# Spreading the kept-back matrix additions of a graph kernel unevenly over the two hyperbolic passes and the hop between them

## The chip, the cores and the metric

One core of one Trainium2 chip runs the whole program. The metric is the device time in microseconds from the first to the last instruction of one execution; the median of three executions is compared. TensorE (PE) multiplies matrices, VectorE (DVE) and ScalarE (ACT) do elementwise work, GpSimd (POOL) issues indirect DMAs, and SyncE (SP) issues plain DMAs. Each engine runs its own list of instructions and waits for the others on semaphores.

## The reference, cut to what matters

A graph of 12500 nodes with 64 features and 200000 edges passes through four layers, each followed by a residual and a layer norm.

```python
# layer 0: hyperbolic aggregation, two hops over all edges
for _ in range(2):
    res = relu(logmap(project(mobius_add(expmap(e[tail], p), expmap(rel[type], p))), p) + ricci * 1e-7)  # p = expmap0(e[head])
    e = l2_normalize(mean of res over the edges of each head)
    out = 0.5 * out + e
# layers 1 to 3: six aggregations that are linear in the gathered rows
agg = segment_sum(x[src], dst)      # and the small dense products and gates around it
```

The first layer is nonlinear in each edge, so each edge's row is gathered and worked on. The six later aggregations only need the matrix that counts how many edges run from one node to another. The kernel builds that matrix once in device memory (called mat, float16, in two halves mat_0 and mat_1) and multiplies by it six times.

## The kernel before, in words

The edges are sorted into 1664 tiles of 128 edges, in 52 groups of G = 32 tiles. The program goes through these stages.

**Preparation.** The edges are sorted, their lists and one-hot matrices are stored, and mat is zeroed and then filled by additions. One addition (add_tile, line 736) is an indirect DMA issued by POOL that adds 128 float16 counts to 128 places of mat. The groups are ordered in 13 batches of STREAMS = 4, so that there are 13 x 32 x 4 = 1664 additions. Stream q holds the additions k with k % 4 = q. Before each addition POOL waits for the semaphore added_to[q] until the one before it in the same stream has landed, since two additions in flight could touch the same place. Nine batches are added at once in the preparation (1152 additions). The other four (LATER) are kept back: their addresses and counts lie in two lists inside the room of xs, which nothing else writes until the second hop, and LATE_ADDS = 512 additions are left.

**Two hyperbolic passes (run_pass, m = 0 and 1).** POOL gathers the rows of the tails: gather (lines 751 to 763) issues 32 indirect DMAs for a group into one of two buffers of rows, after a wait for the group's index list (loaded) and for the buffer (rows_free, which DVE gives back two thirds through the group that used it). DVE waits for the gather of its group (hyp_group), then computes the messages (messages, from line 1992). In DVE's list the group's work is interleaved with the additions of the last group's sums (add_half, line 2143). ACT answers four times per group and copies PE's fetched rows of the heads (line 1324). PE fetches the heads of the next group (line 1038) and sums the messages (line 1075). POOL's program in run_pass is: gather group 0, gather group 1, then 50 times (some kept-back additions, one gather). Pass m issues own = 256 of the kept-back additions, five or six ahead of each of the 50 gathers. Behind the last gather POOL waits until all gathers have landed and until this pass's additions have landed, and then arrives at the barrier.

**The barrier (meet).** All five engines add to one counter and wait until all have arrived. There is one at the end of each pass (pass0, pass1) and one at the end of each hop (hop0, hop1).

**The hops.** Between the passes the sums are normalized, the table of rows is rebuilt on DVE, ACT and PE and stored by SP, in 14 stores. POOL has nothing to do in it but to meet. After the second pass the second hop ends layer 0, and xs is loaded anew.

**Six dense passes (run_dense, m = 2 to 7).** SP reads mat in units, PE multiplies. They need mat complete, and that is why POOL waits for all additions in pass 1.

The lines that matter here:

```python
own = LATE_ADDS // 2
for k in range(own * g // LATE_GROUPS, own * (g + 1) // LATE_GROUPS):
    add_late(own * m + k)
gather(m, i + 1, h)
...
pool.wait_ge(added_to[q], (len(AT_ONCE) * G + own * (m + 1) // STREAMS) * 16)
```

Of the kernel before, what the change touches and what calls it, by code (L numbers as in the profile page):

```python
# [35 lines left out]
G = 32  # L36
# [5 lines left out]
GROUPS = 52  # L42
# [33 lines left out]
STREAMS = 4  # L76
BATCHES = GROUPS // STREAMS
LATER = (2, 5, 8, 11)
AT_ONCE = [b for b in range(BATCHES) if b not in LATER]
LATE_ADDS = len(LATER) * G * STREAMS  # L80
LATE_GROUPS = GROUPS - 2
assert BATCHES * STREAMS == GROUPS
HEAVY = 2048
assert E // (HEAVY + 1) <= P
# [54 lines left out]
def build(nc, a, out):  # L139
    ctx = ExitStack()  # L140
    with ctx:
# [3 lines left out]
        def sem(name):  # L145
            return ctx.enter_context(nc.semaphore(name))
# [227 lines left out]
        added_to = [sem(f"added_to_{q}") for q in range(STREAMS)]  # L374
# [33 lines left out]
        def meet(eng, k):  # L408

            eng.drain().then_inc(arrived, 1)  # L410
            eng.wait_ge(arrived, EPB * k)

        def until(eng, s, v):

            if v > 0:
                eng.wait_ge(s, v)
# [18 lines left out]
        for v in [ALONG] * 2 + [AGAINST] * 4:  # L435
            for _ in v.sweeps:
                for _, k0, kn, sources in v.units:
                    transfers = 2 if v is ALONG and k0 + kn > NB else 1
                    unit_ends.append((unit_ends[-RING] if len(unit_ends) >= RING else 0) + 16 * transfers)
# [38 lines left out]
        def edges_of(batch, q):  # L478

            if batch in LATER:  # L480
                return late_to[:, LATER.index(batch), q, :], late_n[:, LATER.index(batch), q, :]
            k = AT_ONCE.index(batch) % 2
            return edge_to[k][q], edge_n[k][q]
# [3 lines left out]
        def _(sp):  # L487
# [112 lines left out]
            def run_dense(m):  # L600

                shape, done = ALONG if m < 4 else AGAINST, units_before(m)

                def load_unit(s, j):

                    (half_, c0, w), (v, k0, kn, _) = shape.sweeps[s], shape.units[j]
                    step, far = done + shape.n * s + j, min(kn, NB - k0) if v is None else kn
                    r, near = step % RING, slice(P * c0, P * c0 + P * w)
                    sp.wait_ge(unit_free, step + 1)
                    if v is None:  # L610
                        sp.dma_start_transpose(ring[r][:, 0:far, 0:w * P], mat[half_][near, P * k0:P * k0 + P * far]).then_inc(unit_here[r], 16)
                    else:
                        sp.dma_start(ring[r][:, 0:kn, 0:w * P], mat[v].rearrange("(k p) c -> p k c", p=P)[:, k0:k0 + kn, near]).then_inc(unit_here[r], 16)
                    if far < kn:
                        sp.dma_start(ring[r][:, far, 0:w * P], heavy_near[half_][:, near]).then_inc(unit_here[r], 16)

                for s in range(len(shape.sweeps)):
                    for j in range(shape.n):
                        load_unit(s, j)
                        if shape.n * s + j == RING - 1:  # L620
                            sp.dma_start(table_lin.rearrange("(b p) c -> p b c", p=P), x3[:, 0:NB, :]).then_inc(x3_stored, 16)
                meet(sp, BN[f"pass{m}"])
# [92 lines left out]
        @block.gpsimd  # L715
        def _(pool):
            pool.wait_ge(filled, GROUPS * 16)
            for i in range(0, GITERS):
                for h in range(2):

                    until(pool, staged, 2 * i + (h + 1))
                    for c in range(HC):
                        pool.indirect_dma_start(  # L723
                            out=payload[:, :], out_offset=bass.IndirectOffsetOnAxis(ap=addr[:, h, c:c + 1], axis=0),
                            in_=stage[:, h, c, :], in_offset=None,
                            bounds_check=TILES * P - 1, oob_is_err=False).then_inc(sent[h], 16)
            for h in range(2):
                pool.wait_ge(sent[h], GITERS * HC * 16)
            pool.wait_ge(zeroed, ZEROED)

            def add_tile(batch, q, t, before_):

                to, n = edges_of(batch, q)
                if before_:
                    pool.wait_ge(added_to[q], before_ * 16)
                pool.indirect_dma_start(  # L736
                    out=mat_flat[q // 2][:, :], out_offset=bass.IndirectOffsetOnAxis(ap=to[:, t:t + 1], axis=0),
                    in_=n[:, t:t + 1], in_offset=None, compute_op=ALU.add,
                    bounds_check=COLS[q // 2] * P * NB * P - 1, oob_is_err=False).then_inc(added_to[q], 16)

            for i, batch in enumerate(AT_ONCE):
                for t in range(G):
                    for q in range(STREAMS):
                        if t == 0:
                            pool.wait_ge(edges_ready, STREAMS * batch + q + 1)
                        add_tile(batch, q, t, G * i + t)
            for q in range(STREAMS):
                pool.wait_ge(added_to[q], len(AT_ONCE) * G * 16)
            meet(pool, BN["prep0"])

            def add_late(k):

                i, t, q = k // (G * STREAMS), k // STREAMS % G, k % STREAMS
                add_tile(LATER[i], q, t, G * (len(AT_ONCE) + i) + t)

            def gather(m, i, h):

                until(pool, loaded[h], 16 * i + ((m + 1) * LOADED + 16))
                until(pool, rows_free, 2 * i + (m * FREE + h + 1))
                for t in range(G):  # L760
                    pool.indirect_dma_start(  # L761
                        out=rows[:, h, t, :], out_offset=None, in_=table_hyp[:, :],
                        in_offset=bass.IndirectOffsetOnAxis(ap=pay[:, h, t, 0:1], axis=0)).then_inc(S["gathered", m][h], 16)

            def run_pass(m):
                gather(m, 0, 0)
                gather(m, 0, 1)
                own = LATE_ADDS // 2
                for i in range(0, ITERS - 1):
                    for h in range(2):  # L770
                        g = 2 * i + h
                        for k in range(own * g // LATE_GROUPS, own * (g + 1) // LATE_GROUPS):
                            add_late(own * m + k)
                        gather(m, i + 1, h)
                for h in range(2):
                    pool.wait_ge(S["gathered", m][h], ITERS * G * 16)
                for q in range(STREAMS):
                    pool.wait_ge(added_to[q], (len(AT_ONCE) * G + own * (m + 1) // STREAMS) * 16)
                meet(pool, BN[f"pass{m}"])

            def run_dense(m):

                pool.wait_ge(x3_stored, 16 * (m - 1))
                far = 1 if m < 4 else 0
                pool.indirect_dma_start(  # L785
                    out=heavy_x3, out_offset=None, in_=table_lin[:, :],
                    in_offset=bass.IndirectOffsetOnAxis(ap=heavy_idx[:, far:far + 1], axis=0)).then_inc(heavy_here, 16)
                pool.wait_ge(heavy_here, 16 * (m - 1))
                meet(pool, BN[f"pass{m}"])

            run_pass(0)
            meet(pool, BN["hop0"])
            run_pass(1)
            meet(pool, BN["hop1"])
            run_dense(2)
            meet(pool, BN["gru0"])
            run_dense(3)
            meet(pool, BN["gru1"])
            for l in range(2):
                run_dense(4 + 2 * l)  # L800
                meet(pool, BN[f"c{l}a"])
                run_dense(5 + 2 * l)
                meet(pool, BN[f"c{l}b"])
# [1651 lines left out]
```

## Time and profile before

| | us |
|---|---|
| median of 3 executions | 17854.44 (17850.36 to 17854.71) |
| profiled execution, its own time | 17935.51 |
| span of the profile | 17933.4 |
| busy POOL, DVE, PE, ACT | 7522.0, 8108.6, 11697.9, 1865.3 |
| pass 0, from its first gather to its last sum | 4734.4 to 7462.5 |
| hop 0, up to the first gather of pass 1 | 7462.5 to 7553.7 |
| pass 1, to its last sum | 7553.7 to 10284.2 |

The profiled execution is one run of the program; it took 81 us longer than the median of the others. The views used below are: the windows (busy time of each engine in a stretch), the waits (who waited for whom), the groups (instructions by line with busy time, mean length in ns and the idle time before them), and the timeline (start, length, engine, line, operation, output and input; in brackets the idle time of the engine before the instruction and what ended it). "issue" means that the engine waited for nothing that the profile shows. POOL's instruction here is the issue of an indirect DMA, and the transfer goes on behind it.

### The profile page before, as it was taken

The numbers are of one execution on the slowest core, as the hardware profiler recorded it, in microseconds if no ns is written. First come the engines' busy times: TensorE is split into PE (matmuls) and PEld (weight loads), VectorE is DVE, ScalarE is ACT, GpSimd is POOL, SyncE is SP. The second block draws the span as 40 slices with busy tenths as digits, with TensorE's granted clock in tenths as the row PEclk, the third lists the DMA queues.
The fourth block names the chain that finished last, engine by engine and source line by source line (L and its number), as shares of the span: only waits on it lengthen the run. The fifth ranks groups of instructions, "written<-read, shape, count | busy, mean of one in ns | idle before, by whom it ended". The sixth has DMA issues, their size and how long they took to land. (4 is left out here: it accounts for less than half of the span.)

```text
span 17933.4 us, 236049 instructions
## 1 busy us (share of the span) xinstructions
PE 11697.9 (65%) x91170; PEld 10290.0 (57%) x91170; DVE 8108.6 (45%) x14652; ACT 1865.3 (10%) x3455; POOL 7522.0 (42%) x6602
## 2 busy tenths in 40 slices
PE   3444377776255655565565556666677979979797
PEld 1222266665255555555555456666666969879697
DVE  7777677777377777677777710020003010010101
ACT  0000022221022222122222100010001000000000
POOL 5777657777777777577777600000000000000000
PEclk6555566666555555555555589989998989989898
DMA  9920166666344444354444499979996969989698
GB/s 341 378 76 2 35 173 168 173 178 158 86 135 139 137 136 137 109 140 138 135 139 135 116 199 237 242 149 238 240 229 217 368 221 369 358 294 366 226 368 300
DMA packets 4230517, 3579.63 MB, mean 200 GB/s; under 512 B 3190029, under 2 KB 3543585, under 8 KB 4135414
## 3 DMA queue, kind: packets, MB, share of 16 engines
q1 hardware_dynamic: 3652213, 3055.65, 55.1%
q0 software_dynamic: 397504, 181.65, 8.3%
q10 hardware_dynamic: 179712, 327.24, 5.4%
q8 instruction: 756, 12.39, 0.3%
q14 instruction: 332, 2.71, 0.0%
HBM read 2223.07 MB, written 682.34 MB: 162 GB/s over the span
## 5 line engine op out<-in xcount | busy, mean ns | idle before, releaser
L761 POOL DMA_INDIRECT room<-table_hyp,pay x3328 | 3233.8, 972 | 1170.0 <-issue 1013.6
L1115 PE MATMUL pair<-room,side 128*128 128x192 bf16 x30694 | 2782.2, 252 | 863.7 <-DMA side<-mat 837.5
L1115 PEld LDWEIGHTS pair<-room,side 128*128 128x128 f16 x30694 | 2589.8, 100 | 1017.9 <-DMA side<-mat 639.6
L1115 PE MATMUL pair<-room,onehot 128*128 128x192 bf16 x31058 | 2766.1, 249 | 493.1 <-DMA onehot<-mat 471.7
L1115 PEld LDWEIGHTS pair<-room,onehot 128*128 128x128 f16 x31058 | 2570.1, 99 | 652.5 <-DMA onehot<-mat 561.2
L1038 PE MATMUL pair<-room,side 128*128 x6656 | 1548.0, 426 | 1988.7 <-DMA side<-head_turned 1982.8
L785 POOL DMA_INDIRECT sc<-table_lin,heavy_idx x6 | 5.7, 946 | 6689.1 <-DMA table_lin<-room 6689.1
L2228 DVE TENSOR_REDUCE acc<-pair 128x128 f32<-128x384 f32 (+1 forms) x314 | 145.3, 525 | 5869.5 <-PE pair L1115 5869.5
L1038 PEld LDWEIGHTS pair<-room,side 128*128 128x128 f32 x6656 | 1448.7, 327 | 2072.7 <-issue 2070.2
L736 POOL DMA_INDIRECT mat<-sc x1152 | 1782.6, 1547 | 784.0 <-issue 298.7
L723 POOL DMA_INDIRECT payload<-room x1600 | 1561.0, 976 | 599.6 <-issue 487.5
L736 POOL DMA_INDIRECT mat<-xs x512 | 938.7, 1833 | 156.1 <-issue 148.1
L1075 PEld LDWEIGHTS pair<-xs,onehot 128*128 128x128 f32 x3328 | 717.7, 332 | 195.5 <-issue 195.5
L1075 PE MATMUL pair<-xs,onehot 128*128 128x64 f32 x3328 | 736.9, 423 | 108.9 <-ACT xs L1355 108.8
L1075 PEld LDWEIGHTS pair<-head,onehot 128*128 128x128 f32 x3328 | 717.7, 332 | 148.1 <-issue 148.1
L1075 PE MATMUL pair<-head,onehot 128*128 128x64 f32 x3328 | 736.9, 423 | 59.4 <-ACT head L1355 59.4
L949 PE MATMUL pair<-pay,side 128*128 128x1 f32 x1664 | 363.0, 352 | 402.4 <-issue 402.4
L949 PEld LDWEIGHTS pair<-pay,side 128*128 128x128 f32 x1664 | 358.8, 332 | 424.1 <-issue 424.1
L1402 ACT COPY onehot<-pair 128x512 f32<-128x512 f32 x56 | 34.1, 609 | 5090.3 <-PE pair L1148 2929.1
L823 PE MATMUL pair<-onehot,notbefore 125*125 125x490 bf16 x320 | 213.8, 668 | 533.5 <-DVE room L1662 533.5
L823 PEld LDWEIGHTS pair<-onehot,notbefore 125*125 125x125 bf16 x320 | 57.5, 180 | 772.7 <-DVE room L1662 772.7
L1915 DVE TENSOR_TENSOR onehot<-sc,pair 128x4096 bf16<-128x4096 f32 x104 | 455.1, 4418 | 52.7 <-PE pair L976 50.9
(445 smaller groups left out, 14689.0 us busy)
## 6 DMA issues: line engine op xcount, KB each, us to landing
mat<-xs SPq DMA_DIRECT2D x208, 1568.0 KB, 33.8
onehot<-mat SPq DMA_DIRECT2D x308, 1024.0 KB, 7.9
side<-mat SPq DMA_DIRECT2D x280, 1024.0 KB, 7.9
onehot<-mat SPq DMA_DIRECT2D x264, 896.0 KB, 7.4
side<-mat SPq DMA_DIRECT2D x240, 896.0 KB, 7.3
side<-head_turned ACTq DMA_DIRECT2D x832, 256.0 KB
onehot<-head_hots SPq DMA_DIRECT2D x208, 1024.0 KB, 4.9
head_turned<-side ACTq DMA_DIRECT2D x416, 256.0 KB
```

Of the source, the lines that this page charges most:

```text
L723: pool.indirect_dma_start(out=payload[:, :], out_offset=bass.IndirectOffsetOnAxis(ap=addr[:, h, c:c + 1], axis=0), in_=stage[:, h, c, :], ...
L736: pool.indirect_dma_start(out=mat_flat[q // 2][:, :], out_offset=bass.IndirectOffsetOnAxis(ap=to[:, t:t + 1], axis=0), in_=n[:, t:t + 1], ...
L761: pool.indirect_dma_start(out=rows[:, h, t, :], out_offset=None, in_=table_hyp[:, :], in_offset=bass.IndirectOffsetOnAxis(ap=pay[:, h, t, ...
L785: pool.indirect_dma_start(out=heavy_x3, out_offset=None, in_=table_lin[:, :], in_offset=bass.IndirectOffsetOnAxis(ap=heavy_idx[:, far:far ...
L823: nc.tensor.matmul(place[0:EP, 0:CH * NB], notbefore[0:EP, 0:EP], hot_c, start=False, stop=False, skip_group_check=True)
L949: last = nc.tensor.matmul(ps_weight[:, bass.ds(b, 1)], hot_half[u][:, j * P:j * P + P], pay[:, h, HG * u + j, 3:4].bitcast(FP32), start=Fa ...
L1038: last = nc.tensor.matmul(ps_heads[q % 2][:, j * TW:j * TW + TW], sel_t[:, q % 2, j * P:j * P + P], flat_tab[:, bass.ds(b * TW, TW)], star ...
L1075: last = nc.tensor.matmul(sums[:, bass.ds(at, D)], onehot[:, h, t, :], head[h][:, t, 0:D], start=False, stop=False, skip_group_check=True)
L1115: last = nc.tensor.matmul(banks[c // 2][:, D3 * (c % 2):D3 * (c % 2) + D3], block_, x3[:, sources[k], :], start=j + k == 0 and c % 2 == 0, ...
L1402: nc.scalar.copy(u[:, 0:4, :], bank[0][:, :].rearrange("p (b c) -> p b c", c=P))
L1915: V.tensor_tensor(by_heavy[k], over(v, P), heavy_on[k].unsqueeze(1).to_broadcast([P, G, P]), ALU.is_equal)
L2228: V.reduce_sum(o, v, axis=AX.X)
```

## The change

Three constants replace the even halves. Each pass issues 184 of the kept-back additions ahead of its 50 gathers (three or four each, where it was five or six) and 44 behind its last gather. Another 56 are issued in POOL's program after the barrier of pass 0 and before that of hop 0. 2 x (184 + 44) + 56 = 512, all of them. The order of the additions and the wait of each stream stay. The wait for the additions at the end of a pass stays in pass 1 alone, where it asks for all 416 of each stream; in pass 0 it goes.

```diff
@@ -79,6 +79,8 @@
 LATE_ADDS = len(LATER) * G * STREAMS
 LATE_GROUPS = GROUPS - 2
+BESIDE, BEHIND, IN_HOP = 184, 44, 56
+assert 2 * (BESIDE + BEHIND) + IN_HOP == LATE_ADDS
@@ -765,17 +767,20 @@
             def run_pass(m):
                 gather(m, 0, 0)
                 gather(m, 0, 1)
-                own = LATE_ADDS // 2
+                done = m * (BESIDE + BEHIND + IN_HOP)
                 for i in range(0, ITERS - 1):
                     for h in range(2):
                         g = 2 * i + h
-                        for k in range(own * g // LATE_GROUPS, own * (g + 1) // LATE_GROUPS):
-                            add_late(own * m + k)
+                        for k in range(BESIDE * g // LATE_GROUPS, BESIDE * (g + 1) // LATE_GROUPS):
+                            add_late(done + k)
                         gather(m, i + 1, h)
+                for k in range(BESIDE, BESIDE + BEHIND):
+                    add_late(done + k)
                 for h in range(2):
                     pool.wait_ge(S["gathered", m][h], ITERS * G * 16)
-                for q in range(STREAMS):
-                    pool.wait_ge(added_to[q], (len(AT_ONCE) * G + own * (m + 1) // STREAMS) * 16)
+                if m == 1:
+                    for q in range(STREAMS):
+                        pool.wait_ge(added_to[q], GROUPS // STREAMS * G * 16)
                 meet(pool, BN[f"pass{m}"])
@@ -789,6 +794,8 @@
             run_pass(0)
+            for k in range(BESIDE + BEHIND, BESIDE + BEHIND + IN_HOP):
+                add_late(k)
             meet(pool, BN["hop0"])
             run_pass(1)
             meet(pool, BN["hop1"])
```

## Rows read from the trace of the kernel before

**Rows 1.** The windows: pass 0, pass 1, the hop between them (busy time and count)

```profile
4734.00:7462.00 2728.00, 1598.97 (x6864) 1448.84 (x6864) 2046.55 (x5097) 563.74 (x935) 2085.07 (x1920) 0.52 0.48 135
7554.00:10284.00 2730.00, 1599.02 (x6864) 1450.39 (x6864) 2047.21 (x5097) 563.74 (x935) 2087.09 (x1920) 0.52 0.48 135
7462.00:7554.00 92.00, 66.71 (x294) 57.66 (x294) 26.96 (x47) 22.66 (x40) 0.34 (x1) 0.50 0.22 59
```

**Rows 2.** The waits of DVE over both passes (total, times, longest)

```profile
DVE sc L1992 <- DMA room<-table_hyp,pay: 793.6, 102, 35.4
```

**Rows 3.** The groups of POOL: pass 0, then the additions of pass 1

```profile
L761 POOL DMA_INDIRECT room<-table_hyp,pay x1664 | 1616.0, 971 | 513.9 <-issue 506.8 <-DMA pay<-payload 6.7 <-DMA room<-table_hyp,pay 0.3
L736 POOL DMA_INDIRECT mat<-xs x256 | 469.0, 1832 | 78.0 <-issue 73.2 <-DMA mat<-xs 4.9
...
L736 POOL DMA_INDIRECT mat<-xs x256 | 469.6, 1834 | 78.0 <-issue 75.0 <-DMA mat<-xs 3.1
```

**Rows 4.** The timeline of POOL around one batch of five additions

```profile
6000.88 0.95 POOL L761 DMA_INDIRECT room<-table_hyp,pay  x1 [0.30 <-issue]
6002.13 1.61 POOL L736 DMA_INDIRECT mat<-xs  x1 [0.30 <-issue]
6004.05 1.58 POOL L736 DMA_INDIRECT mat<-xs  x1 [0.30 <-issue]
6005.93 3.65 POOL L736 DMA_INDIRECT mat<-xs  x1 [0.30 <-issue]
6009.89 1.55 POOL L736 DMA_INDIRECT mat<-xs  x1 [0.30 <-issue]
6011.74 1.55 POOL L736 DMA_INDIRECT mat<-xs  x1 [0.30 <-issue]
6013.59 1.01 POOL L761 DMA_INDIRECT room<-table_hyp,pay  x1 [0.30 <-issue]
```

**Rows 5.** The timeline of DVE: one group's start, and the start of the next

```profile
6005.39 0.22 DVE L1992 TENSOR_TENSOR sc<-room,head 128x32 f32<-128x32 f32 x1 [5.63 <-DMA room<-table_hyp,pay]
6005.88 2.28 DVE L1996 TENSOR_TENSOR side<-head,room 128x2048 f32<-128x2048 f32 x1
...
6059.35 0.22 DVE L1992 TENSOR_TENSOR sc<-room,xs 128x32 f32<-128x32 f32 x1 [9.58 <-DMA room<-table_hyp,pay]
```

**Rows 6.** The timeline at the end of pass 0

```profile
7403.66 0.95 POOL L761 DMA_INDIRECT room<-table_hyp,pay  x1 [0.31 <-issue]
7406.23 0.22 DVE L1992 TENSOR_TENSOR sc<-room,xs 128x32 f32<-128x32 f32 x1 [7.45 <-DMA room<-table_hyp,pay]
...
7461.27 1.22 DVE L2143 TENSOR_TENSOR acc<-acc,pair 128x1024 f32 x1 [7.17 <-PE pair L1075]
```

**Rows 7.** The timeline of hop 0

```profile
7473.24 6.69 DVE L1500 TENSOR_TENSOR room<-acc,stat 128x6272 f32<-128x6272 f32 x1
...
7552.88 0.33 SPq L540 DMA_DIRECT2D rel<-rel_rows  x1
...
7553.66 0.95 POOL L761 DMA_INDIRECT room<-table_hyp,pay  x1 [149.05 <-DVEq L2159]
```

**Rows 8.** The timeline at the end of pass 1

```profile
10225.28 0.95 POOL L761 DMA_INDIRECT room<-table_hyp,pay  x1 [0.30 <-issue]
...
10282.94 1.22 DVE L2143 TENSOR_TENSOR acc<-acc,pair 128x1024 f32 x1 [7.17 <-PE pair L1075]
```

**Rows 9.** Additions back to back in the preparation (groups), and a landing (DMA issues)

```profile
L736 POOL DMA_INDIRECT mat<-sc x1024 | 1584.5, 1547 | 503.8 <-issue 268.9 <-DMA mat<-sc 234.8
...
payload<-room POOLq DMA_INDIRECT x1600, 2.1
```

**Rows 10.** The timeline of PE and ACT around one group of DVE's

```profile
6004.38 7.09 PE L1075 MATMUL pair<-xs,onehot 128*128 128x64 f32 x32
...
6041.20 0.51 ACT L1324 COPY xs<-pair 128x416 f32<-128x416 f32 x1 [1.21 <-PE pair L1038]
```

## The prediction

> **What bounds the kernel now.** I read the windows first, to see whose stage this is. Only the two hyperbolic passes and the hop between them issue kept-back additions, and those three stretches last 2728, 2730 and 92 us [rows 1]. In a pass POOL is busy 2085 us and DVE 2047 us, so busy time alone does not tell them apart. The waits do. DVE waits for the gather at 102 of its 104 group starts, 793.6 us in all [rows 2]; the first wait of each pass is some 35 us, so about 7.2 us are left at each of the other 100. POOL in its turn waits for next to nothing: of its 592 us idle in pass 0, 580 are the 0.3 us gap that stands between any two of its instructions ("issue") [rows 3]. It issues without a pause from the first gather of a pass to the last, and DVE follows it. **POOL's issue sets the pace of the passes.**
>
> The timeline gives the sizes. In a group DVE needs 6059.35 - 9.58 - 6005.39 = 44.4 us of its own and waits 5 to 10 us [rows 5]. POOL's share of the same group is 32 gathers, (1616.0 + 506.8) / 52 = 40.8 us, and 5.12 additions. An addition is 1.55 us and a gap of 0.30, so 1.85 us [rows 4]; over the pass it comes to (469.0 + 78.0) / 256 = 2.14 us [rows 3]. The difference is one long addition in each batch of five: the third took 3.65 us, beginning 0.05 us after DVE's multiply at line 1996, which reads two operands in SBUF and takes 2.28 us [rows 4, 5]. That stall belongs to DVE's group and not to the number of additions. Over the pass it is 547 - 256 x 1.85 = 73 us, or 1.5 us per batch. Together 40.8 + 5.12 x 2.14 = 51.8 us per group.
>
> **Part 1: 72 additions fewer beside the groups of each pass.** 256 becomes 184, or 3.68 per gather. If the stall stays with the group, each addition taken out is worth 1.85 us; if it went with the additions, 2.14. The last and first additions of a batch are the ones next to the stall, and some batches now have only three, so that a gather can be what is blocked; I take 1.9, nearer to the lower end because the stall follows DVE's multiply. 2 x 72 x 1.9 = 274 us, with ends of 266 and 308. The group period becomes 51.8 - 1.44 x 1.9 = 49.1 us. DVE's own 44.4 us is below that, so DVE still waits about 4.6 us per group, also at the batches of three (40.8 + 3 x 1.85 + 1.5 = 47.9 us), and POOL stays the bound: no part of the gain is cut off by DVE. The other chains have room too. ACT's last copy of the next group's heads ends at 6041.7, 8 us ahead of the end of DVE's own 44.4 us. PE's sums of a group end at 6011.5, 11.7 us behind the end of DVE's own work on it (6005.39 - 5.63); DVE takes them up about 13 us into its next group, which would leave 1 us even if it never waited for a gather [rows 10, 5]. PE is busy 1599 of 2728 us at a granted clock of 0.52 [rows 1].
>
> **Part 2: 44 additions behind the last gather of pass 0.** The cover is DVE's last group. From the end of the last gather's issue, 7404.6, DVE starts at 7406.2 and ends its last sum at 7462.5: 57.9 us [rows 6]. As POOL is still the bound, POOL is not ahead of DVE when it comes to this point, and the cover is not longer than that (DVE may begin 2 us later, as it does where additions follow a gather; 6001.8 to 6005.4 is 3.6 us [rows 4, 5]). 44 additions need 44 x 1.85 = 81.4 us, plus the stalls of one whole group, of which I count 3 us (1.5 at line 1996, as much at the later multiplies of two SBUF operands). POOL reaches the barrier 84.6 us behind its last gather, and the other four engines wait for it: 84.6 - 57.9 = 26.7 us are added. Ends: 23.5 with no stall, 36.3 at 2.14 each. The wait for landed additions goes here, and it is worth nothing, for they had landed long before.
>
> **Part 3: 56 additions in hop 0.** The cover is 91.2 us, from 7462.5 to the first gather of pass 1 at 7553.7, in which POOL had nothing to issue [rows 6, 7]. 56 x 1.85 = 103.6 us is more than that already. Then there is DVE's multiply at line 1500, which takes 6.69 us and reads acc and stat, both in SBUF [rows 7]. The row of line 1996 shows what such an operation does to an addition that starts under it: it ends about 1.4 us behind the operation. One of the 56 starts in each 1.85 us, so one will be held for 5 to 6.7 us; I count 6. From the last arrival to the first gather it is 0.8 us (7552.9 to 7553.7). 103.6 + 6 + 0.8 = 110.4, and 110.4 - 91.2 = 19.2 us are added. Ends: 13.2 with no stall, 36 with 2.14 each and the whole 6.69. The Trainium skill, page "SBUF — State Buffer", section "Who interferes with whom", says that a vector instruction with two SBUF inputs contends with a GpSimd instruction that reads SBUF, and that the one that comes second is blocked until the first is done. The third addition of rows 4 agrees with it; by the rule the hop pays up to the 6.7 us, without it nothing.
>
> **Part 4: 44 additions behind the last gather of pass 1.** The cover is the same: 10226.2 to 10284.2, 57.9 us [rows 8]. Here POOL must also see the last additions landed; the nearest row for a small indirect store is 2.1 us [rows 9]. 26.7 + 2.1 = 28.8 us are added, ends 23.5 and 38.4. The dense stages behind are not touched: they take the same matrix, and nothing else of POOL's moved. SP and ACT issue what they issued. The queue of POOL's DMAs carries the same transfers.
>
> **The sum.** -274 + 26.7 + 19.2 + 28.8 = -199 us. The profiled execution took 17935.5 us, so it would take 17736; it stands 81 us above the median, and nothing in the passes depends on that, so I take the 199 us from the median: 17854.4 - 199 = **17655 us**. With the ends, the gain in the passes is 266 to 308 and the cost at the three barriers 60 to 111, so 155 to 248 us are left: 17606 to 17700.
>
> **The rivals.** *Dear additions in a row (slower).* Beside the gathers a stream's next addition mostly comes a group later. Behind the last gather and in the hop they come back to back, and each waits until the fourth before it has landed. At 1.85 us each that is 7.4 us, and if a landing took longer the landing would set the pace. The 144 moved additions have 57.9 + 91.2 + 57.9 = 207 us of cover, and the gain beside the groups is 274; so the change loses if each costs over (274 + 207) / 144 = 3.3 us. At 3.95 us, what the stalled one of rows 4 takes with its gap, they cost 569, and the time is 17854 - 274 + 362 = 17942 us. Against it: in the preparation 1024 of them in a row took (1584.5 + 503.8) / 1024 = 2.04 us each, with 235 us of waits for landings [rows 9], beside far heavier DMA. At 2.04 the moved ones would cost 27 us more than I count: 17682, inside my range. I give slower 0.04.
>
> *Another bound just below POOL.* If the heads' fetches, the index loads or the gathers' landings hold the group at some 50.4 us, the gain in the passes halves: 17854 - 137 + 75 = 17792 us. For it: the landings of gathers vary (1.6 us behind the last issue at the pass end, 3.6 where additions follow [rows 6, 4, 5]). Against it: POOL does not wait for landings within a pass, DVE's own 44.4 us contains all of its other waits, and its wait for the gather is never under 5 us in these groups. 0.06.
>
> *Everything is covered.* If POOL got ahead of DVE, as it would if DVE's group were longer than POOL's, the cover behind the last gather would grow by up to a gather's 41 us, and parts 2 and 4 would cost nothing: 17655 - 55 = 17600, or 17580 with the hop covered as well. It needs a DVE group of over 49 us, and the rows say 44.4. 0.07.
>
> **How the numbers follow.** The main case has 0.83, and its own range is 17606 to 17700. The likelier of the misses lie at 17580 to 17600 and at 17792; to hold the time 8 times in 10 I open the range a little on both sides: 17595 to 17715. A measurement of this kernel tells about 0.2% from no change, 36 us. All cases but the first rival are faster by more than that, and between it and them lies little: faster 0.94, same 0.02, slower 0.04.
>
> **What would show it.** In the profile after: DVE's waits at line 1992 fall from 7.2 to some 4.6 us per group, and its total from 794 to about 530; the starts of groups lie 49 us apart. POOL's additions between two gathers number three or four, one of them still long. Behind each last gather stands a row of 44 with gaps of 0.3 us, and its end lies about 27 us behind DVE's last sum; DVE's first instruction of the hop is then released by POOL, 85 us behind the last gather. In the hop one addition near line 1500 is held for some 6 us, and the first gather of pass 1 comes 110 us after the barrier. The forecast is wrong if the period stays above 50 us, if the rows of 44 show waits for landings (a pace over 2.1 us), or if DVE no longer waits for the gather at all.

## The result, and the profile after

The changed kernel took 17753.4 us (median of 4 executions, 17747.5 to 17773.0) against 17854.6 us on the same chip: a ratio of 0.9946, 95% interval [0.9929, 0.9963], so 101 us faster. The forecast was 199 us faster. Timed again on another chip it took 17787.3 us against 17895.0, ratio 0.9942 [0.9928, 0.9955], 108 us faster.

The wait that [rows 2] show at 793.6 us, in the waits of DVE in the changed kernel (line 1999 is what line 1992 was):

```profile
DVE sc L1999 <- DMA room<-table_hyp,pay: 547.5, 102, 35.5
```

DVE still waits for the gather at 102 of 104 groups, 4.8 us each where it was 7.2. So POOL is still what sets the pace, as forecast (530 had been expected). The end of pass 0, in the timeline of the changed kernel, answers to [rows 6]:

```profile
7282.81 1.00 POOL L763 DMA_INDIRECT room<-table_hyp,pay  x1 [0.30 <-issue]
7284.12 1.61 POOL L738 DMA_INDIRECT mat<-xs  x1 [0.30 <-issue]
7286.03 3.46 POOL L738 DMA_INDIRECT mat<-xs  x1 [0.30 <-issue]
...
7340.81 1.22 DVE L2150 TENSOR_TENSOR acc<-acc,pair 128x1024 f32 x1 [7.17 <-PE pair L1082]
...
7367.37 1.54 POOL L738 DMA_INDIRECT mat<-xs  x1 [0.30 <-issue]
...
7374.18 0.21 DVE L1514 TENSOR_SCALAR stat<-degree 128x98 f32<-128x98 f32 x1 [32.14 <-POOLq L412]
```

DVE's last sum ends at 7342.0, 58.2 us behind the last gather as before. The 44 additions go on to 7368.9, and then 5.3 us more pass before the barrier opens. DVE waited 32.1 us for POOL. I had counted the additions and their stalls (85 us, and 85.1 it is) and nothing for the way from POOL's last issue to the opening of the barrier. The hop (timeline, against [rows 7]):

```profile
7384.64 6.69 DVE L1507 TENSOR_TENSOR room<-acc,stat 128x6272 f32<-128x6272 f32 x1
...
7386.02 6.73 POOL L738 DMA_INDIRECT mat<-xs  x1 [0.30 <-issue]
...
7481.88 1.54 POOL L738 DMA_INDIRECT mat<-xs  x1 [0.30 <-issue]
7488.95 1.00 POOL L763 DMA_INDIRECT room<-table_hyp,pay  x1 [5.52 <-DVEq L2166]
```

One addition is held by the long multiply, 5.2 us longer than its 1.54, and ends 1.4 us behind it, as forecast. From the barrier at 7374.2 to the first gather of pass 1 it is 114.8 us, where it was 90.8: again some 5 us of arrival that were not in the sum. Pass 1 ends in the same way (timeline, against [rows 8]):

```profile
10042.44 1.00 POOL L763 DMA_INDIRECT room<-table_hyp,pay  x1 [0.30 <-issue]
...
10127.15 1.55 POOL L738 DMA_INDIRECT mat<-xs  x1 [0.30 <-issue]
...
10135.33 0.81 DVE L2308 MEMSET rel<- 128x896 f32 x1 [33.53 <-POOLq L412]
```

The three barriers together cost 32.1 + 24.0 + 33.5 = 90 us, where 75 were forecast. That leaves most of the missing 98 us beside the groups, and these two profiles do not settle it alone: the first profile of before took 17935 us, 81 above its timed runs, that of the changed kernel 20 above. Between the two, the time from the first gather of a pass to its last went from 5343 to 5103 us over both passes, 240 less. With 90 lost at the barriers 150 would be left, and the timed runs gave 101. This was the first thing to settle.

### The profile page after: what moved, and what is told of

The parts are those of the page before. It is cut to its first block and busy times, and to the rows that moved or that the text cites. A ratio compares the mean times of both kernels' runs of the same rounds, so it can differ in the third digit from the quotient of the medians.

```text
span 17771.2 us, 236048 instructions
## 1 busy us (share of the span) xinstructions
PE 11687.8 (66%) x91170; PEld 10282.0 (58%) x91170; DVE 8111.8 (46%) x14652; ACT 1863.5 (10%) x3455; POOL 7563.6 (43%) x6602
## 5 line engine op out<-in xcount | busy, mean ns | idle before, releaser
L763 POOL DMA_INDIRECT room<-table_hyp,pay x3328 | 3287.9, 988 | 1026.1 <-issue 1013.4
```

What stands on the lines that cost most here:

```text
L763: pool.indirect_dma_start(out=rows[:, h, t, :], out_offset=None, in_=table_hyp[:, :], in_offset=bass.IndirectOffsetOnAxis(ap=pay[:, h, t, ...
```

## The experiments

**A second profile of before, and one of the changed kernel on the same chip.** No edit.

> The kernel before, unchanged, for a second profile of it. Theory P (its first profiled execution, 17935 us, was one with slower passes than usual): the group period in this profile is under 51.7 us, near 51.3, and the gathers of both passes together take some 5300 us instead of 5343. Theory Q (the passes were as usual and another stage was slow in it): the period is 51.8 us again, and the stages ahead of the first gather and behind the last are together some 50 us shorter than the 12442 us they took there. Timed: no change.

> The changed kernel, unchanged, on the same chip as the others of this call. About 100 us faster than before, as measured; a period of 49.4 us; its three barriers cost 90 us over those of before.

Timed, before again took 17890.3 us, ratio 0.9998 [0.9989, 1.0007]. The groups of POOL in the two passes of before again (pass 0, then pass 1; the mean in ns is the second number behind the bar; the 148.9 us of idle time is the hop):

```profile
L761 POOL DMA_INDIRECT room<-table_hyp,pay x1664 | 1609.8, 967 | 513.7 <-issue 506.5 <-DMA pay<-payload 6.9 <-DMA room<-table_hyp,pay 0.3
L736 POOL DMA_INDIRECT mat<-xs x256 | 463.1, 1809 | 78.0 <-issue 75.0 <-DMA mat<-xs 3.0
...
L761 POOL DMA_INDIRECT room<-table_hyp,pay x1664 | 1599.7, 961 | 655.7 <-issue 506.5 <-DVEq L2159 148.9 <-DMA room<-table_hyp,pay 0.3
L736 POOL DMA_INDIRECT mat<-xs x256 | 457.3, 1786 | 78.0 <-issue 74.7 <-DMA mat<-xs 3.4
```

And of the changed kernel, on the same chip:

```profile
L763 POOL DMA_INDIRECT room<-table_hyp,pay x1664 | 1638.8, 985 | 513.7 <-issue 506.8 <-DMA pay<-payload 6.9
L738 POOL DMA_INDIRECT mat<-xs x184 | 347.6, 1889 | 56.1 <-issue 56.1
...
L763 POOL DMA_INDIRECT room<-table_hyp,pay x1664 | 1646.0, 989 | 512.3 <-issue 506.5 <-DVEq L2166 5.5 <-DVEq L2124 0.3
L738 POOL DMA_INDIRECT mat<-xs x184 | 342.4, 1861 | 56.1 <-issue 56.1
```

Theory P holds: the first profile of before had slower passes than this one. Its additions took 1832 and 1834 ns [rows 3], here 1809 and 1786, and its gathers of both passes 5343 us, here 5299.6. The stages of the two profiles of one chip ("gathers" is the time from the first gather of a pass to the end of its last one):

| stage, us | before again | changed |
|---|---|---|
| up to the first gather | 4728.7 | 4734.7 |
| gathers of pass 0 | 2657.8 | 2549.4 |
| to the first gather of pass 1 | 148.9 | 205.2 |
| gathers of pass 1 | 2641.8 | 2551.3 |
| behind the last gather | 7710.5 | 7741.7 |
| span | 17887.7 | 17782.2 |

So the passes give 199 us, the barriers take 56 + 31 = 87, and the rest is small: 105 us in the spans, 108 in the timed runs. The sum closes. An addition taken from beside the groups was worth 199 / 144 = 1.4 us, not the 1.85 of its issue, and not the 1.9 that I took.

The same rows say where the other 0.47 us went. Take 0.95 us for a gather that nothing holds and 1.55 for such an addition. What is left over is the time in which POOL was held, that is, in which an issue took longer than when nothing disturbs it: in before again (1609.8 - 1580.8) + (463.1 - 396.8) = 95 us in pass 0 and 79 in pass 1; in the changed kernel 120 and 122. The holds grew by 68 us in all, and 144 x 1.85 - 68 = 198 us, which is the measured gain. Forecast was that they stay.

**The kernel with less only: what the forecast had as its one gain, alone.** The changed kernel without 144 of its additions. (This diff and those that follow are against the changed kernel and cut to the lines that matter.)

```diff
-BESIDE, BEHIND, IN_HOP = 184, 44, 56
+BESIDE, BEHIND, IN_HOP = 184, 0, 0      # and the last wait asks for 92 late ones per stream
```

> Leaves out 144 of the 512 kept-back additions: 184 per pass stay beside the groups, none behind the last gather and none in the hop. Theory A (the sizes of the profiles hold in the timed runs, and the timed loss against the forecast sits where the profile shows it): the passes give 240 us and the three barriers cost nothing, so about 240 us faster than before, some 17615. Theory B (the timed runs of the kernel before already go at a faster pace in the passes than its profiled one, by about 60 us in all, and less is left to gain beside the groups): about 190 us faster, some 17665, and the profile shows 240 all the same. Theory C (the extra at the barriers is dearer in the timed runs than in the profile): 240 us faster.

17690.7 us against 17885.1, ratio 0.9891 [0.9876, 0.9906]: 194 us faster, as theory B had it, while its own passes have a period of 49.4 us like the changed kernel's. It agrees with the 199 us of the table above.

**Without the hop's 56.** Leaves them out.

```diff
+BESIDE, BEHIND, IN_HOP = 184, 44, 0
```

> Leaves out the 56 additions of the hop; 184 beside and 44 behind the last gather stay in each pass. Theory A and B: the hop falls back by 24 us, so 24 us faster than the changed kernel (some 17730), and the ends of the two passes cost 32 and 33 us against less-only. Theory C (barriers dearer in timed runs): the step from less-only to here is over 90 us rather than 66.

17759.6 us, ratio 0.9927 [0.9914, 0.9941]: 69 us slower than less only, on the same chip, where 65 were expected; theory C, with over 90, falls. The waits of DVE show the two barriers:

```profile
DVE rel L2309 <- POOLq L413: 33.5, 1, 33.5
DVE stat L1515 <- POOLq L413: 32.5, 3, 32.1
```

In the less-only kernel the same two waits are 0.4 and 0.8 us.

**What holds POOL: one operand of DVE's multiply from PSUM.** The changed kernel, and then also before, with the 128x2048 multiply at the head of each group reading zeros from PSUM (one column, repeated) instead of the tails' rows (so the products of head and tail are left out; the length stays 2.3 us).

```diff
-TT(prod, hd[:, :, 0:D], t_[:, :, 0:D], MUL)
+TT(prod, hd[:, :, 0:D], ps_iota[:, 0:1].unsqueeze(1).to_broadcast([P, G, D]), MUL)
```

> The changed kernel with one operand of DVE's first multiply (128x2048) taken from PSUM and of zeros, so that the products of head and tail in the first step are zero; its length stays 2.3 us. If it is the two SBUF operands that hold POOL, the long addition of 3.4 us (or the long gather) of each group disappears, a group loses about 1.4 us, the two passes 140 us, and the tail behind the last gather 2 us each: some 140 us faster than the changed kernel. If the hold comes from something else at that moment (the DMA of the relation rows, DVE's start as such), the long ones stay and the time is that of the changed kernel.

17661.4 us, on the chip where the changed kernel took 17787.3: 126 us faster, where 140 were expected, and the mean addition of pass 0 fell from 1889 to 1592 ns. The hold of the additions is the multiply's, and 1.2 us per group are its price. The gathers are still held for 54 and 59 us in the two passes.

> The kernel before with one operand of the 128x2048 multiply from PSUM and of zeros, as it was done to the changed kernel. Theory H (the stalls under that multiply shift with the batch size and eat the missing part of the gain beside the groups): without them the step from 5.12 to 3.68 additions per group is worth 1.44 x 1.85 = 2.7 us of the period, where it was 2.0 in the two profiles of one chip with the stalls; the period here is 50.9 against 48.25. Theory I (the additions beside are worth 1.4 us each for another reason): the step stays 2.0 us, the period here 50.2.

> The changed kernel with the same multiply taken from PSUM, on the same chip. Theory H: faster than the other kernel of this call by 265 us beside the groups less 90 at the barriers, 175 us. Theory I: by 200 less 90, 110 us. Its period is 48.25 us as before.

The groups of POOL in pass 0 of before with that multiply:

```profile
L761 POOL DMA_INDIRECT room<-table_hyp,pay x1664 | 1620.8, 974 | 513.6 <-issue 506.5 <-DMA pay<-payload 6.8 <-DMA room<-table_hyp,pay 0.3
L736 POOL DMA_INDIRECT mat<-xs x256 | 413.5, 1615 | 80.2 <-issue 75.3 <-DMA mat<-xs 5.0
```

and of the changed kernel with it:

```profile
L763 POOL DMA_INDIRECT room<-table_hyp,pay x1664 | 1632.0, 981 | 513.6 <-issue 506.8 <-DMA pay<-payload 6.8
L738 POOL DMA_INDIRECT mat<-xs x184 | 293.0, 1592 | 56.1 <-issue 56.1
```

Now the holds are 57 us in the one and 59 in the other, and the time of the pass's gathers fell from 2621.4 to 2487.9 us: 133.5 us for 72 additions, 1.85 each. In pass 1 the holds are 58 and 69 us, and it fell from 2623.4 to 2497.5 us: 125.9 us, 1.75 each. Over both passes an addition is worth 1.80 us. The period went from 50.8 to 48.2 us. Timed, 17824.5 and 17658.2 us, ratios 0.9963 [0.9949, 0.9976] and 0.9872 [0.9857, 0.9887] to before: 166 us apart, where the change itself gave 101 and 108. Theory I falls, and H holds in this: without that multiply's hold the gain beside the groups is nearly the one that the issue times give, and with it 0.47 us of each addition is lost.

How it comes about can be read in the timeline of the changed kernel. In two of its groups POOL has

```profile
5012.84 1.67 POOL L738 DMA_INDIRECT mat<-xs  x1 [0.30 <-issue]
5014.81 3.49 POOL L738 DMA_INDIRECT mat<-xs  x1 [0.30 <-issue]
...
5412.19 1.56 POOL L738 DMA_INDIRECT mat<-xs  x1 [0.30 <-issue]
5414.05 2.44 POOL L763 DMA_INDIRECT room<-table_hyp,pay  x1 [0.30 <-issue]
...
5419.32 1.96 POOL L763 DMA_INDIRECT room<-table_hyp,pay  x1 [0.30 <-issue]
```

and DVE at these two places

```profile
5014.08 0.22 DVE L1999 TENSOR_TENSOR sc<-room,xs 128x32 f32<-128x32 f32 x1 [1.06 <-DMA room<-table_hyp,pay]
5014.58 2.28 DVE L2003 TENSOR_TENSOR side<-xs,room 128x2048 f32<-128x2048 f32 x1
...
5412.84 0.22 DVE L1999 TENSOR_TENSOR sc<-room,xs 128x32 f32<-128x32 f32 x1 [5.56 <-DMA room<-table_hyp,pay]
5413.32 2.29 DVE L2003 TENSOR_TENSOR side<-xs,room 128x2048 f32<-128x2048 f32 x1
...
5419.26 1.21 DVE L2008 TENSOR_TENSOR side<-room,side 128x1024 f32<-128x1024 f32 x1
```

In the first, DVE has only 1.06 us left to wait, starts 1.5 us behind the last gather, and its multiply catches the second addition just as it begins: 1.9 us lost. In the second the batch is over, and the first gather is caught, 1.5 us; a later gather is caught again, by the shorter multiply of line 2008, 1.0 us. The two profiles of one chip say how often. The additions were held for 66 and 60 us per pass in before again and for 62 and 57 in the changed kernel, hardly less although 72 of them are gone. The gathers were held for 29 and 19 us there and for 58 and 65 here. Sorted by their place in the group (from the timeline, each gather's length less 0.95), the first three gathers behind a batch make 4.1 and 4.0 us of it before and 27.5 and 30.1 after; the other places together make 6 and 20 us more after. In before again five additions filled the time in which DVE's multiplies at the head of a group fall; shorter batches leave gathers to be caught there.

Sorted by DVE's place when the held issue began, the 68 us by which the holds grew are 16 us under the 128x2048 multiply, 50 us at the two 128x1024 multiplies that begin 4.8 and 5.9 us behind it (lines 2000 and 2001, after 2007 and 2008), and 3 us elsewhere. At those two POOL was held for 1.6 and 1.2 us per pass in before again and for 25.5 and 26.8 in the changed kernel. In [rows 4] the fifth addition begins at 6011.74, 0.04 us ahead of the second of them, and is not held (timeline of the kernel before):

```profile
6011.78 1.22 DVE L2001 TENSOR_TENSOR side<-room,side 128x1024 f32<-128x1024 f32 x1
```

With the operand from PSUM the two hold POOL in before as well, for 29 and 30 us, and in the changed kernel for 30 and 36. So the long hold at the head put POOL where its last additions slipped past the two short multiplies, and the smaller batches lost that. The places of the holds are shown; that it is this shift is read from the timelines and not tested by itself. Which holds a given batch size leads to I cannot derive ahead, as they hang on the phase of two loops.

**Additions sized to the idle time.**

```diff
+BESIDE, BEHIND, IN_HOP = 204, 28, 48
```

> All 512 additions, 204 beside the groups, 28 behind each last gather and 48 in the hop, sized to what lies idle: 28 x 1.85 + 2 of stall + 5 until POOL arrives is 59 us against 58 of cover, 48 x 1.85 + 5 + 5 is 99 against 91. Beside the groups 40 more than in the changed kernel, at 1.66 us each: 67 us dearer. At the barriers: 90 us are saved but for 9. Theory A: about 15 us faster than the changed kernel, some 17740. Theory B (an addition beside the groups is worth less in timed runs, 1.3 us): 52 us dearer against 81 saved, about 29 us faster, some 17725. If the last additions hide less than I think, the same as the changed kernel.

17768.2 us, ratio 0.9934 [0.9920, 0.9947], 117 us faster than before; the changed kernel is 101 and 108 faster on other chips, so 9 to 16 us better, which the intervals do not part. Its barriers at the ends of the passes are nearly free (2.8 and 4.2 us of waits for POOL). But its passes take 5172.7 us, 65 more than the 5108.0 of less only on the same chip (184 beside the groups there too), so each of the 40 additions that came back costs 1.6 us, nearly the 1.85 that it saves at a barrier. Its holds are 120 and 121 us per pass, against 124 and 126 in less only and 95 and 79 in before again: they grew on the way from 256 additions to 204 and little from 204 to 184. One price for an addition does not hold over the whole way.

**The floor.** All 512 late additions left out.

```diff
+BESIDE, BEHIND, IN_HOP = 0, 0, 0
```

> Leaves out all 512 kept-back additions. This shows the floor of the passes. Theory A: POOL's gathers with their stalls need 41 to 43 us per group, DVE's own 44.5 us and about 1 us of wait become the bound, 45.6 us per group instead of 51.8: about 620 us faster, some 17235. Theory B: the same floor, from a start that is 60 us lower: about 560 us faster, some 17295. Rival D (PE's or ACT's chain holds the group above DVE's own time): a period over 46.5 us, less than 530 us faster.

17229.7 us, ratio 0.9632 [0.9619, 0.9646], 655 us faster. DVE's waits there:

```profile
DVE sc L2000 <- DMA room<-table_hyp,pay: 68.7, 2, 35.4
DVE sc L2000 <- issue: 22.7, 102, 0.6
```

Only the first gather of each pass is waited for. The period is 44.8 us, DVE's own time and 0.2 of a gap (I had put 1 us there): no other chain stands between, and rival D of this run falls. The gain is above both theories' (620 and 560 us), as each counted that 1 us: 0.8 us less in each of 102 groups is 82 us, which makes them 702 and 642, and B is the nearer.

**The second hop as cover.** All additions, 184 per pass beside the groups, 27 behind each last gather, 43 in the first hop, 47 in the second; DVE copies the list of the last ones out of the room of xs.

```diff
+BESIDE, BEHIND, IN_HOP, LAST_HOP = 184, 27, 43, 47
...
-                if m == 1:                               # at the end of run_pass
-                    for q in range(STREAMS):
-                        pool.wait_ge(added_to[q], GROUPS // STREAMS * G * 16)
...
             run_pass(1)
+            pool.wait_ge(cleared, 2)
+            for k in range(LATE_ADDS - LAST_HOP, LATE_ADDS):
+                add_late(k, True)
+            for q in range(STREAMS):
+                pool.wait_ge(added_to[q], GROUPS // STREAMS * G * 16)
             meet(pool, BN["hop1"])
```

> All 512 additions: 184 beside the groups of each pass as in the changed kernel, 27 behind each last gather, 43 in the first hop and 47 in the second hop, where nothing of POOL's stood before (their list is copied by DVE out of the room of xs, 0.5 us, and the dense passes start behind the second hop's barrier). Each part is sized to the idle time of POOL: 27 x 1.85 + 2.4 + 5 = 57 of 58 us; 43 x 1.85 + 5 + 5 = 90 of 91; 47 x 1.85 + 14 + 5 = 106 of 106. If the barriers are what the changed kernel loses, it keeps the whole gain of less-only, about 190 us faster than before and 90 faster than the changed kernel. If additions in the second hop hold DVE's long operations up, or overshoot, 20 to 40 us less.

17708.6 us, ratio 0.9897 [0.9882, 0.9912]: 186 us faster than before, and 79 faster than the changed kernel on the same chip. It keeps nearly all of less only (194 us, on another chip). The second hop is 114 us long instead of 105: its first addition started 9.1 us after the last of the pass, and three were held for 4.9 to 5.2 us each under DVE instructions of 6.69 us (all its holds are 20 us).

**The additions of mat_0 in dense pass 2.** Its first 7 sweeps read mat_1 alone, and POOL is idle there; SP waits for the additions ahead of the eighth.

```diff
+BESIDE, BEHIND, IN_HOP, LAST_HOP = 56, 27, 43, 47        # the 256 of mat_1
...
+                    if m == 2 and s == 7:                # SP, ahead of the eighth sweep
+                        for q in range(2):
+                            sp.wait_ge(added_to[q], GROUPS // STREAMS * G * 16)
...
+                if m == 2:                               # POOL, in run_dense
+                    for k in range(LATE_ADDS // 2):
+                        i, t, q = k // (2 * G), k // 2 % G, k % 2
+                        add_tile(LATER[i], q, t, G * (len(AT_ONCE) + i) + t, True)
```

> All 512 additions. The 256 of mat_0 wait until dense pass 2, whose first 7 sweeps read mat_1 alone; SP waits for them ahead of the eighth. Of the 256 of mat_1, 144 stand in the idle times as in the kernel with the second hop used, 112 beside the groups (56 per pass, one or two each). POOL's group becomes 40.8 + 1.12 x 1.85 + 2.3 of stalls = 45.2 us, which is DVE's own 44.6 and little more: the passes end up some 420 us shorter than with 184 each, 600 us faster than before if dense pass 2 takes the additions for nothing. It is bound by its transfers, so it may not: 256 indirect additions of 128 descriptors each could cost it 50 to 250 us. Theory F (they only take gaps): 17290. Theory G (they take bandwidth from the loads of mat): 17340 to 17540.

> The same, but it leaves out the 256 additions of mat_0. Nothing of POOL's stands in dense pass 2, so the difference to the kernel that has them there is their price in it: 0 under theory F, 50 to 250 us under theory G. About 600 us faster than before, some 17290.

17407.2 us against 17931.8, ratio 0.9706 [0.9693, 0.9719]: 525 us faster than before, the fastest kernel with all its additions. Without those of mat_0 it is 17349.7 us, so they cost 57 us. POOL's group there, and its additions beside the groups of pass 0; then the wait of SP ahead of the eighth sweep, and the matmuls behind it:

```profile
L756 POOL DMA_INDIRECT mat<-room x256 | 395.3, 1544 | 347.0 <-DMA mat<-room 300.0 <-issue 41.4 <-DMA sc<-table_lin,heavy_idx 5.6
...
L756 POOL DMA_INDIRECT mat<-xs x56 | 95.0, 1697 | 17.1 <-issue 17.1
...
SPq L624 <- DMA mat<-room: 60.5, 1, 60.5
...
10539.06 6.05 PE L1146 MATMUL pair<-room,onehot 128*128 128x192 bf16 x48 [60.25 <-DMA onehot<-mat]
```

With two streams instead of four in a row, and the transfers of the dense pass around them, the additions do wait for landings: 300 us; which of the two makes them wait is not separated. The issue of the last ends at 10531.7, and SP, which could have gone on to the eighth sweep at 10472.7, waits 60.5 us for it, and PE behind it 60.3. That wait is the price, and not the bandwidth of theory G: up to the eighth sweep the loads take 720.4 us from the first one, against 712.3 without these additions, 8 us more. The 57 us lie in G's range by luck, and neither theory counted the wait. In these two profiles the hyperbolic passes are 19 us shorter with the additions than without, which makes up for a part of it. The passes have a period of 45.0 us.

## Why the prediction missed

- *POOL sets the pace and goes on setting it.* Right: DVE waits at 102 groups, 4.8 us each for a forecast 4.6; no other chain comes between, down to a period of 44.8 us.
- *Part 1, an addition beside the groups is worth 1.9 us.* **This is the step that failed.** It was 1.4 in the pair of profiles of one chip. The term was 274 us and measured 199. The reason that I gave for the low end, that the hold belongs to DVE's group and stays, was itself wrong: the hold came to 87 us per pass before and 121 after in that pair, since it depends on where in the batch DVE's multiplies fall. I had seen that a gather can be what is blocked, and counted no loss for it. With the long multiply's hold taken away the term is 259 us, 1.80 each, so little else is wrong with it. My range had ends of 1.85 and 2.14; it had no end at which the hold grows.
- *The basis.* I took durations from a profile that stood 81 us above the timed runs and said that nothing in the passes depends on that. The passes of the second profile, on another chip, were 43 us shorter, and that is again hold: 217 us over both passes in the first profile of before, 175 in the second. So the hold of the kernel before is not a fixed number either. In the first pair of profiles the gain beside the groups is 240 us, in the second 199: of the 75 us that the term is short, 34 show in the very profile that the forecast was built on, and 41 come with the basis.
- *Parts 2 to 4, the barriers.* The mechanism and each order of events were right, with the additions' pace of 1.85 us, one held for 5.2 us in the hop, and POOL the last to arrive at three barriers. The terms were each about 5 us short (32, 24 and 33 for 27, 19 and 29): between POOL's last issue and the opening of a barrier lie 5.3, 4.8 and 6.6 us, which no row of before showed since there POOL had been done long before. The 2.1 us counted for the landing in part 4 are inside the 6.6 us. An addition that began 1.4 us into the multiply of 6.69 us took 6.73 us and ended 1.4 us behind it. By the Trainium skill, page "SBUF — State Buffer", section "Who interferes with whom", a vector instruction with two inputs in SBUF contends with a GpSimd instruction that reads SBUF. The trace agrees, with the issue of an indirect DMA as the GpSimd instruction; the inference in the same section that a tensor_tensor does not stall a DMA issued by GpSimd does not hold for this issue.
- *Rivals.* Additions in a row stayed at 1.85 us, so the slower one did not happen; nor did full cover. "Another bound just below POOL" gave a time (17792) nearer to the 17753 measured than the forecast's, but for a wrong reason: nothing else bounded.

## What to carry to other kernels

Where work is moved to stand beside another stage, ask who waits for its end: in the dense pass a wait of 60 us, and not the work, was the price. Where an engine is held by another's instruction, count the hold per phase and not per group: a changed batch size moves it, and it can grow. Issue time moved out of a saturated loop is only free up to the idle time less the way to the barrier, here 5 us; past that it costs at least what it saved. Before sizes are taken from one profile, compare its time with the timed runs: what stands between them may be in the very loop that is changed.

## What the runs showed of the hardware

An indirect DMA that POOL issues while a DVE multiply with two SBUF operands runs is held until 1.4 us (an addition) or 0.8 to 0.9 us (a gather) behind its end: an addition of 1.54 us took 6.73 us under a 6.69 us multiply and 3.49 under a 2.28 us one. It is not held by the 128x2048 multiply with one operand in PSUM (mean addition 1592 ns for 1889). One that began just ahead of a multiply was not held: in the changed kernel an addition begun at 5020.47, 0.02 us ahead of line 2008, took its 1.54 us. From the end of POOL's last indirect DMA issue to the opening of a barrier it took 4.8 to 6.6 us, the 6.6 with the landing of the last addition in it. The same kernel took 17854.6, 17885.1, 17895.0, 17881.6 and 17931.8 us (medians) in five sets of runs, 0.4% apart, where 0.03 to 0.3% lie between the fastest and slowest run of one set.
